# A two-layer recurrent block on one core: the drive of the scan moves from an SBUF ring to PSUM, with three work banks and a new order of items

## The chip, the cores and the metric

The kernel runs on one core of a Trainium2 chip. The metric is the time of one execution on the device, in microseconds (us), and less is better. Five engines run side by side and meet only at semaphores: PE multiplies matrices into PSUM, DVE (VectorE), ACT (ScalarE) and POOL (GpSimd) work on elements, and SP starts transfers. Each engine takes its instructions strictly in order.

## The reference

`x` is 4 sequences of 512 tokens with 128 features. Two layers follow, each of the form `x = x + s * silu(f)`, where `s` is a sequence mixer and `f` a mixture of experts, both fed with the layer norm of `x`.

- Layer 0 mixes with gated attention, `u * (square(relu(q k / 512)) v)`, then a matrix; its experts are a shared one and 8 routed ones, 2 of them picked per token out of 2 of 4 groups.
- Layer 1 mixes with a selective scan; its experts are 8 of width 512, 2 picked per token.

The change touches the scan. For each of 256 channels and 16 states, over the 512 tokens of a sequence:

```python
dA = exp(delta * A);  dBu = delta * u * B      # B: one value per token and state
h[t] = dA[t] * h[t-1] + dBu[t]
y[t] = sum over states of h[t] * C[t]
```

## The kernel before

The order of all work is written out as one list of 550 items, `SCHEDULE`. An item such as `cast.1.3` or `slot_h.20` has a kind and numbers. Each engine walks the same list from the front and issues, for each item, its own part of it; `elif kind == ...` branches hold these parts. So an item that PE cannot start yet also holds back every later item of PE, and the same is so on each engine.

The four sequences go through layer 1's scan one after another (i = 0 to 3). The 256 channels lie as 2 halves of 128 partitions, so one state of one sequence is a tile of 128 x 2 x 512 = 128 x 1024 elements, fp32. One state is one step, 64 in all, and step g (= 16 i + n) consists of three kinds of items:

- `cast.i.n`: PE spreads row B of state n over 128 partitions into one of two PSUM banks, `p_b` (L880); ACT computes `decay = exp(delta * A)` into one of 3 SBUF slots (two instructions, L699); DVE multiplies `du` (= delta * u, SBUF) by `p_b` into a slot of `ring`, an SBUF ring of 8 tiles (L1214). This product is the drive.
- `step.i.n`: DVE scans (L1227), in place in the ring slot, with `decay` as the factor and the slot's drive as the addend; POOL then multiplies the slot by the row of C (L498), which a transfer started by SP has spread over 128 partitions (`cs`, 4 slots).
- `sum.i.n`: for every two states the two products are added (L383: on POOL for i = 0 to 2, on DVE for i = 3), and PE adds the result over all pairs into two PSUM banks, `p_y`, with an identity matrix (L895).

PE may prepare `p_b` for two steps ahead of DVE's product, and DVE's product may run up to three steps ahead of its scan. The ring slot is taken by the product, and given back when PE has read it.

Around the scan lie layer 0 for the next sequence, the routing, and layer 1's experts. Those run as 46 slots of 128 rows (two groups of 23; a group can start when both its sequences are routed): SP loads 578 KB of expert weights and 64 KB of rows per slot, and a slot is `slot_t` (PE transposes, ACT copies, L707), `slot_h` (four matmuls L929, ACT four relu L714) and `slot_y` (four matmuls L936, DVE adds the bias, L1288; SP writes the result out). POOL scatters rows into slots (`scatter`, L510) and gathers them back (`gather.0` to `gather.3`, 8 indirect transfers each, L521); `mix` and `done` (DVE, ACT) end a sequence, `scan_out` (L1235, L1240) ends its scan, `open` lets SP load a group. All matmul results other than `p_b` and `p_y` go through four PSUM banks, `work`, taken in turn: job number n waits until job n - 4 is read out.

PSUM has 8 banks, all of them used: 4 `work`, 2 `p_b`, 2 `p_y`.

Of the kernel before, what the change touches and what calls it, by code (L numbers as in the profile page):

```python
# [88 lines left out]
stats.0.0 norm.0.0 xt.0.0 stats.0.1 stats.0.2 u0.0.0 norm.0.1 norm.0.2 v0.0.0 base.0 sh_gate.0 u0.0.1 v0.0.1  # L89
score.0.0 xt.0.1 score.0.1 score.0.2 sh_up.0 score.0.3 xt.0.2 logits.0.0 stats.0.3 base.1 norm.0.3 attn.0.0  # L90
attn.0.1 logits.0.1 xt.0.3 logits.0.2 sh_out.0 wout.0 logits.0.3 u0.1.0 soft_a.0.0 score.1.0 x1.0 stats.1.0
v0.1.0 v0.1.1 norm.1.0 sh_gate.1 soft_b.0.0 group.0 sh_up.1 group.1 xt.1.0 score.1.1 group.2 u1.0.0 u1.0.1
score.1.2 u0.1.1 rank.0.0.0 score.1.3 base.2 rank.0.0.1 sh_out.1 rank.0.0.2 attn.1.0 rank.0.0.3 rank.0.0.4
# [5 lines left out]
cast.0.12 cast.0.13 step.0.11 step.0.12 pairs.1 base.3 xproj.1 sum.0.6 attn.2.0 cast.0.14 dt.1.0 attn.2.1 dt.1.1
sum.0.7 soft_a.1.0 sum.0.8 sum.0.9 step.0.13 soft_b.1.0 step.0.14 softplus.1 sh_out.2 v0.3.0 cast.0.15 cast.1.0  # L100
wout.2 oct.0 score.3.0 rank.1.0.0 sum.0.10 cast.1.1 sum.0.11 gate1.1.0 u0.3.0 sum.0.12 rank.1.0.1 score.3.1
sum.0.13 step.0.15 step.1.0 rank.1.0.2 rank.1.0.3 score.3.2 sum.0.14 rank.1.0.4 pick.1.0.0 u0.3.1 pick.1.0.1
step.1.1 x1.2 cast.1.2 rank1.0 cast.1.3 v0.3.1 pair_h.0 sum.0.15 step.1.2 stats.1.2 count1.0 score.3.3 step.1.3
route1_slots.0.0 oct.1 gate1.1.1 route1_slots.0.1 scan_out.0 oct.2 sum.1.0 norm.1.2 cast.1.4 attn.3.0 pair_h.1
sum.1.1 sum.1.2 sum.1.3 scatter.0.0 step.1.4 cast.1.5 wo1.0 cast.1.6 step.1.5 oct.3 xt.1.2 pair_h.2 step.1.6
cast.1.7 gate1.2.0 pair_h.3 u1.2.0 sum.1.4 u1.2.1 gate1.2.1 attn.3.1 pair_act.0 sum.1.5 scatter.0.1 sh_gate.3
step.1.7 cast.1.8 cast.1.9 pair_sum.0 logits.1.2 pair_h.4 pair_h.5 pair_h.6 sum.1.6 pair_h.7 sum.1.7 scatter.0.2
u1_sig.2 step.1.8 scatter.0.3 step.1.9 pair_act.1 wout.3 sh_up.3 cast.1.10 cast.1.11 pair_sum.1 step.1.10
step.1.11 xproj.2 sh_out.3 sum.1.8 dt.2.0 x1.3 cast.1.12 cast.1.13 dt.2.1 open.0 stats.1.3 sum.1.9 step.1.12
norm.1.3 step.1.13 softplus.2 cast.1.14 xt.1.3 cast.1.15 slot_t.0 logits.1.3 sum.1.10 slot_t.1 soft_a.1.1  # L110
cast.2.0 slot_h.0 sum.1.11 slot_h.1 sum.1.12 sum.1.13 step.1.14 step.1.15 slot_t.2 soft_b.1.1 rank.1.1.0
cast.2.1 slot_y.0 cast.2.2 slot_t.3 sum.1.14 slot_y.1 slot_h.2 slot_t.4 slot_h.3 slot_t.5 sum.1.15 step.2.0
step.2.1 step.2.2 cast.2.3 slot_y.2 slot_y.3 cast.2.4 step.2.3 slot_h.4 slot_t.6 slot_h.5 slot_t.7 rank.1.1.1
cast.2.5 slot_y.4 slot_h.6 scan_out.1 slot_y.5 sum.2.0 slot_t.8 slot_h.7 slot_y.6 cast.2.6 slot_h.8 sum.2.1
sum.2.2 sum.2.3 step.2.4 rank.1.1.2 step.2.5 step.2.6 sum.2.4 slot_t.9 slot_t.10 cast.2.7 slot_y.7 cast.2.8
step.2.7 slot_h.9 slot_y.8 slot_t.11 slot_h.10 step.2.8 slot_t.12 cast.2.9 rank.1.1.3 slot_y.9 slot_h.11
slot_t.13 rank.1.1.4 step.2.9 slot_y.10 slot_h.12 pick.1.1.0 slot_t.14 cast.2.10 wo1.1 pick.1.1.1 rank1.1
count1.1 slot_y.11 slot_h.13 route1_slots.1.0 slot_t.15 cast.2.11 route1_slots.1.1 slot_y.12 u1.3.0 slot_h.14
sum.2.5 sum.2.6 u1.3.1 slot_t.16 slot_y.13 slot_h.15 sum.2.7 cast.2.12 u1_sig.3 sum.2.8 gate1.3.0 scatter.1.0
slot_t.17 slot_y.14 slot_h.16 sum.2.9 slot_y.15 slot_t.18 slot_h.17 slot_y.16 slot_h.18 scatter.1.1 slot_t.19  # L120
scatter.1.2 slot_t.20 step.2.10 cast.2.13 slot_y.17 slot_y.18 sum.2.10 step.2.11 step.2.12 step.2.13 slot_h.19
slot_t.21 xproj.3 slot_h.20 slot_t.22 slot_y.19 slot_h.21 cast.2.14 slot_y.20 slot_h.22 dt.3.0 slot_y.21
slot_y.22 scatter.1.3 open.1 cast.2.15 dt.3.1 sum.2.11 softplus.3 sum.2.12 sum.2.13 step.2.14 step.2.15 cast.3.0
# [5 lines left out]
slot_h.33 sum.3.4 slot_h.34 step.3.8 slot_t.35 gather.1.0 cast.3.9 slot_y.33 slot_t.36 slot_y.34 slot_h.35
slot_h.36 sum.3.5 step.3.9 sum.3.6 cast.3.10 slot_t.37 slot_y.35 slot_y.36 slot_t.38 slot_h.37 slot_h.38  # L130
slot_t.39 sum.3.7 step.3.10 sum.3.8 slot_t.40 cast.3.11 slot_y.37 slot_h.39 slot_y.38 slot_t.41 cast.3.12
slot_h.40 step.3.11 slot_t.42 slot_y.39 slot_h.41 slot_y.40 cast.3.13 slot_t.43 step.3.12 slot_h.42 step.3.13
slot_y.41 slot_t.44 cast.3.14 slot_h.43 slot_y.42 slot_t.45 cast.3.15 step.3.14 slot_h.44 slot_y.43 step.3.15
# [25 lines left out]
def build(nc, x, pack_a, pack_b, pack_h, cols, rows, experts, out, slot_in, slot_out, c_rows):  # L159
# [11 lines left out]
    with ExitStack() as ctx:  # L171
# [771 lines left out]
        def _(dve):  # L943
# [34 lines left out]
            for item in order:  # L978
# [384 lines left out]
```

## Time and profile before

| What | Value |
|---|---|
| time, median of 3 runs | 560.63 us (559.55 to 561.1) |
| span of the profiled execution | 558.9 us |
| around its span, so that its own time agrees with the median | 1.7 us |
| busy share: DVE, PE, POOL, ACT | 89%, 66%, 62%, 51% |
| first scan starts, last scan ends | 73.6 us, 525.4 us |
| HBM traffic | 111 GB/s over the span |

The profiled execution has no separate time of its own beside its span; it is taken as span plus 1.7 us, which is the median of the runs. Each row of the profile names a line of the kernel, the tiles written and read, their shape, how often the instruction ran, and its busy time. Busy means from start to end of an instruction; an instruction that has started and can't go on is busy too. So a row whose longest is far above its shortest, at equal shape, tells of something that held it.

### The profile page before, as it was taken

Reading aid. Unit: us, or ns where it says so; the run is one execution under the profiler, and the core shown is the slowest. Engines: PE = TensorE matmul, PEld = TensorE weight load, DVE = VectorE, ACT = ScalarE, POOL = GpSimd, SP = SyncE. Lnnn points to the kernel's source line nnn. Section 1 sums busy time; section 2 is a strip of 40 time slices with the busy share of each in tenths; the row PEclk is TensorE's granted clock in tenths of the full one; section 3 lists DMA queues with packets and bytes.
Section 4 is the critical chain, followed back from the end, with each engine's and each line's share of the span. In section 5 each row is a group of like instructions: output and inputs, shape, how many; then the busy total and the mean of one; then the engine's idle time right before and its main releaser. Section 6 shows DMA issues by size and latency. Waiting matters only on the chain.

```text
span 558.9 us, 5817 instructions
## 1 busy us (share of the span) xinstructions
PE 367.7 (66%) x1654; PEld 240.4 (43%) x1654; DVE 495.3 (89%) x550; ACT 285.2 (51%) x556; POOL 344.8 (62%) x178
## 2 busy tenths in 40 slices
PE   4898924575774566798357656678744889494462
PEld 2474312332241322455235455566621677384332
DVE  3459899999999999999999999995976889988975
ACT  2849783538524836555644443346713746364131
POOL 3000045565846458489967786458794899888673
PEclk9999967687976888989757789689958869798795
DMA  8700201110201111111190465555618477786032
GB/s 234 222 1 1 79 19 38 38 56 20 59 19 38 38 34 38 42 39 38 56 307 21 148 188 162 162 153 175 241 56 262 132 222 244 220 273 209 19 85 61
DMA packets 42095, 62.16 MB, mean 111 GB/s; under 512 B 4688, under 2 KB 26448, under 8 KB 42064
## 3 DMA queue, kind: packets, MB, share of 16 engines
q1 hardware_dynamic: 39648, 56.97, 32.7%
q0 software_dynamic: 2048, 4.20, 2.4%
q10 hardware_dynamic: 368, 0.63, 0.6%
q8 instruction: 13, 0.21, 0.2%
q14 instruction: 18, 0.15, 0.1%
HBM read 52.47 MB, written 9.31 MB: 111 GB/s over the span
## 4 chain that ended last, share of the span: by engine, by line
POOL 23%; DVE 21%; issue 18%; PE 3%; DMA 2%; SPq 1%; POOLq 0%; ACT 0%; DVEq 0%
POOL ring L498 10%; DVE ring L1227 8%; POOL sq L521 4%; POOL uv L521 3%; POOL slot_in L510 3%; POOL ring L383 3%; DVE ring L1214 3%; DMA slot_out<-region 2%; PE p_y L895 1%; DVE u L1179 1%; DVE cmp_a L961 1%; PE work L838 1%; DVE X L1047 1%; DVE cmp_a L1267 1%; DMA uv<-slot_out,pos 0%
## 5 line engine op out<-in xcount | busy, mean ns | idle before, releaser
L498 POOL TENSOR_TENSOR ring<-ring,cs 128x1024 f32<-128x1024 f32 x64 | 191.1, 3001 | 178.8 <-DVE ring L1227 178.7
L1227 DVE TENSOR_TENSOR_SCAN ring<-decay,ring 128x1024 f32<-128x1024 f32 x64 | 185.4, 2920 | 0.4
L895 PE MATMUL p_y<-ring,ident 128*128 128x512 f32 x128 | 75.5, 730 | 39.2 <-POOL ring L383 23.9
L699 ACT ACTIVATE decay<-delta,neg_a 128x511 f32<-128x511 f32 x128 | 84.3, 719 | 14.7 <-DVE ring L1227 12.0
L1214 DVE TENSOR_TENSOR ring<-du,p_b 128x1024 f32<-128x1024 f32 x64 | 76.4, 1210 | 3.4 <-PE p_b L880 2.9
L543 ACT ACT_TABLE_LOAD x40 | 51.3, 1283 | 48.4 <-DVE sq L1297 14.1
L383 POOL TENSOR_TENSOR ring<-ring 128x1024 f32<-128x1024 f32 x24 | 62.0, 2597 | 0.4
L895 PEld LDWEIGHTS p_y<-ring,ident 128*128 128x128 f32 x128 | 28.3, 237 | 73.7 <-POOL ring L383 28.8
L510 POOL DMA_INDIRECT slot_in<-XN,pos x32 | 43.8, 1370 | 15.7 <-issue 8.4
L880 PE MATMUL p_b<-bcs,pick_state 96*128 96x512 bf16 x64 | 27.5, 445 | 32.0 <-DVE ring L1214 32.0
L714 ACT ACTIVATE region<-work,region 128x128 f32<-128x128 f32 x108 | 30.6, 372 | 35.0 <-PE work L929 35.0
L929 PE MATMUL work<-region 128*128 128x128 f32 x216 | 34.2, 312 | 11.2 <-DVE region L1288 8.6
L929 PEld LDWEIGHTS work<-region 128*128 128x128 f32 x216 | 31.9, 224 | 14.6 <-DVE region L1288 9.8
L936 PE MATMUL work<-region 128*128 128x128 f32 x216 | 33.0, 304 | 4.9 <-DVE region L1288 4.7
L936 PEld LDWEIGHTS work<-region 128*128 128x128 f32 x216 | 31.0, 218 | 8.1 <-DVE region L1288 6.0
L786 PE MATMUL work<-sq,uv 128*128 128x512 f32 x64 | 30.7, 628 | 5.0 <-DVE region L1153 3.7
L929 PE MATMUL work<-region,early 128*128 128x128 f32 x152 | 24.1, 311 | 14.7 <-DVE region L1288 14.7
L714 ACT ACTIVATE region<-work,early 128x128 f32<-128x128 f32 x76 | 21.6, 374 | 23.9 <-PE work L929 23.8
L1179 DVE SCALAR_TENSOR_TENSOR u<-upad,col,u 128x512 f32<-128x512 f32 x24 | 28.6, 1202 | 1.9 <-ACT u L646 1.3
L929 PEld LDWEIGHTS work<-region,early 128*128 128x128 f32 x152 | 22.5, 223 | 16.4 <-DVE region L1288 15.7
L764 PE MATMUL work<-XNT,wa 128*128 128x512 f32 x40 | 24.1, 701 | 5.7 <-DVE lg L1006 3.1
L707 ACT ACTIVATE region<-work 128x128 f32<-128x128 f32 x46 | 12.9, 287 | 26.9 <-PE work L923 26.9
(180 smaller groups left out, 669.2 us busy)
## 6 DMA issues: line engine op xcount, KB each, us to landing
cs<-c_rows SPq DMA_DIRECT2D x64, 256.0 KB, 3.3
region<-experts SPq DMA_DIRECT2D x27, 578.0 KB, 4.8
early<-experts SPq DMA_DIRECT2D x19, 578.0 KB, 4.6
slot_in<-region SPq DMA_DIRECT2D x2, 1472.0 KB, 16.0
region<-slot_in SPq DMA_DIRECT2D x46, 64.0 KB, 3.8
slot_out<-region SPq DMA_DIRECT2D x46, 64.0 KB
X<-x SPq DMA_DIRECT2D x4, 256.0 KB, 9.5
out<-X SPq DMA_DIRECT2D x4, 256.0 KB, 2.3
```

Of the source, the lines that this page charges most:

```text
L383: eng.tensor_tensor(ring[:, g % N_RING], ring[:, g % N_RING], ring[:, (g - 1) % N_RING], ALU.add)\
L498: pool.tensor_tensor(ring[:, g % N_RING], ring[:, g % N_RING], c, ALU.mult)\
L510: pool.indirect_dma_start(slot_in[g].rearrange("s p d -> (s p) d"), bass.IndirectOffsetOnAxis(ap=pos[:, k, t:t + 1], axis=0), XN[:, t, :], ...
L521: pool.indirect_dma_start(yk[k][:, t, :], None, slot_out[g].rearrange("s p d -> (s p) d"), bass.IndirectOffsetOnAxis(ap=pos[:, k, t:t + 1] ...
L543: act.preload_act_table_set(name)
L699: ins = act.activation(decay[:, g % N_DA, h, 1:S], delta[:, i % 2, h, 1:S], ACT.Exp, scale=neg_a[:, h, n:n + 1])
L714: ins = act.activation(hT[m % 2][:, c, :], bank(item)[:, c * P:(c + 1) * P], ACT.Relu, bias=wst[m % N_W][:, X_B1 + c:X_B1 + c + 1])
L895: ins = pe.matmul(p_y[h][:, :], ident[:, :], ring[:, g % N_RING, h, :], start=(n <= 1 and (i in PAIRED or n == 0)), stop=(n == NS - 1))
L929: ins = pe.matmul(dst[:, c * P:(c + 1) * P], wst[m % N_W][:, X_W1 + c * P:X_W1 + (c + 1) * P], xgT[m % 2], start=True, stop=True)
L936: ins = pe.matmul(dst[:, 0:D], hT[m % 2][:, c, :], wst[m % N_W][:, X_W2 + c * D:X_W2 + (c + 1) * D], start=(c == 0), stop=(c == HC - 1))
L1214: dve.tensor_tensor(ring[:, g % N_RING], du[:, i % 2], p_b[g % 2][:, :].unsqueeze(1).broadcast_to([P, HV, S]), ALU.mult)\
L1227: dve.tensor_tensor_scan(flat, decay[:, g % N_DA].rearrange("p h t -> p (h t)"), flat, 0.0, ALU.mult, ALU.add).then_inc(state_ready, 1)
```

## The change

The product `du * B` no longer goes into a ring slot but into `drive`, one tile of 128 x 1024 in PSUM (two banks). The scan reads `decay` from SBUF and the drive from PSUM, and writes the ring slot. PSUM's two further banks come from `work` (4 to 3) and `p_b` (2 to 1). With one `drive`, the product of step g waits for scan g - 1; with one `p_b`, PE's spreading of step g waits for the product of step g - 1. The wait for a free ring slot moves from the product to the scan. Two waits are added around `rank1` and `count1`, which share a buffer and may now come in another order. All 550 items stay, in a new order.

```diff
-BANKS = 4
+BANKS = 3
...
-        p_b = [ctx.enter_context(nc.psum_tensor(f"p_b{n}", [P, S], F32)) for n in range(2)]
+        p_b = ctx.enter_context(nc.psum_tensor("p_b", [P, S], F32))
+        drive = ctx.enter_context(nc.psum_tensor("drive", [P, HV, S], F32))
...
# PE, cast
-                    if g >= 2:
-                        pe.wait_ge(drive_ready, g - 1)
-                    pe.matmul(p_b[g % 2][:, :], pick_state[:, n:n + 1].broadcast_to([3 * 2 * NS, P]),
+                    if g >= 1:
+                        pe.wait_ge(drive_ready, g)
+                    pe.matmul(p_b[:, :], pick_state[:, n:n + 1].broadcast_to([3 * 2 * NS, P]),
                               bcs[:, i % 2, :], start=True, stop=True).then_inc(b_cast, 1)
...
# PE, count1
+                    pe.wait_ge(picked_ready, item[1] + 2)
...
# DVE, pick
-                            wait_filled(dve, ("count1", g - 1))
+                            wait_filled(dve, ("rank1", g - 1), ("count1", g - 1))
...
# DVE, cast
                     dve.wait_ge(b_cast, g + 1)
+                    if g >= 1:
+                        dve.wait_ge(state_ready, g)
+                    dve.tensor_tensor(drive[:, :, :], du[:, i % 2],
+                                      p_b[:, :].unsqueeze(1).broadcast_to([P, HV, S]), ALU.mult)\
+                        .then_inc(drive_ready, 1)
-                    last = g - N_RING
...
-                    dve.tensor_tensor(ring[:, g % N_RING], du[:, i % 2],
-                                      p_b[g % 2][:, :].unsqueeze(1).broadcast_to([P, HV, S]), ALU.mult)\
-                        .then_inc(drive_ready, 1)
...
# DVE, step: after decay_ready and drive_ready
+                    last = g - N_RING
+                    if last >= 0:
+                        if last // NS in PAIRED and last % 2 == 0:
+                            dve.wait_ge(paired, pairs_upto(last + 1))
+                        else:
+                            dve.wait_ge(summed, sums_upto(last))
-                    flat = ring[:, g % N_RING].rearrange("p h t -> p (h t)")
-                    dve.tensor_tensor_scan(flat, decay[:, g % N_DA].rearrange("p h t -> p (h t)"), flat, 0.0,
+                    dve.tensor_tensor_scan(ring[:, g % N_RING].rearrange("p h t -> p (h t)"),
+                                           decay[:, g % N_DA].rearrange("p h t -> p (h t)"),
+                                           drive[:, :, :].rearrange("p h t -> p (h t)"), 0.0,
                                            ALU.mult, ALU.add).then_inc(state_ready, 1)
```

Of the order, two stretches, before (-) and after (+). Before, casts and steps come in bunches; after, each step stands between its cast and the next:

```diff
-cast.0.0 cast.0.1 step.0.0 score.2.0 wout.1 gate1.0.1 logits.1.0 step.0.1 x1.1 cast.0.2 cast.0.3 cast.0.4
+cast.0.0 x1.1 step.0.0 cast.0.1 step.0.1 cast.0.2 step.0.2 gate1.0.1 cast.0.3 score.2.0 sum.0.1 step.0.3
...
-slot_t.28 slot_h.27 slot_t.29 cast.3.5 slot_y.26 slot_y.27 gather.0.0 slot_h.28 scan_out.2 slot_t.30 slot_h.29
+slot_h.36 cast.3.9 slot_h.37 slot_y.36 slot_t.38 sum.3.5 sum.3.6 sum.3.7 step.3.9 cast.3.10 step.3.10 gather.1.0
```

`gather.0` moves from behind the 52nd step to behind the 56th, `gather.1` from behind the 57th to behind the 59th; `open.1` (the second group's loads) from behind the 46th to behind the 45th.

## Rows read from the trace of the kernel before

**Rows 1.** Busy time of each engine in two stretches (us, x instructions).
```profile
70.00:177.00 107.00, 57.28 (x169) 28.34 (x168) 106.22 (x81) 53.23 (x75) 64.73 (x21) 0.76 0.12 37
290.00:370.00 80.00, 52.85 (x285) 42.97 (x284) 79.52 (x58) 33.27 (x93) 57.67 (x20) 0.78 0.49 147
```

**Rows 2.** Single lines: duration in ns, min/median/max, first and last start.
```profile
L1227 DVE TENSOR_TENSOR_SCAN ring<-decay,ring x64: 2253/2283/8482, 73.6 to 521.0; 128x1024 f32<-128x1024 f32 x64
L1214 DVE TENSOR_TENSOR ring<-du,p_b x64: 1186/1211/1223, 71.3 to 515.7; 128x1024 f32<-128x1024 f32 x64
L498 POOL TENSOR_TENSOR ring<-ring,cs x64: 2334/2373/4384, 75.9 to 525.5; 128x1024 f32<-128x1024 f32 x64
L1179 DVE SCALAR_TENSOR_TENSOR u<-upad,col,u x24: 739/752/2948, 50.1 to 381.0; 128x512 f32<-128x512 f32 x24
L1235 DVE SCALAR_TENSOR_TENSOR u<-u,col,p_y x8: 736/742/743, 218.0 to 544.9; 128x512 f32<-128x512 f32 x8
L991 DVE TENSOR_SCALAR veps<-mv x8: 169/170/7053, 5.4 to 276.6; 128x4 f32<-128x4 f32 x8
L880 PE MATMUL p_b<-bcs,pick_state x64: 376/382/635, 68.0 to 514.8; 96*128 96x512 bf16 x64
```

**Rows 3.** Groups by line: busy us, mean ns of one, idle time before.
```profile
L1227 DVE TENSOR_TENSOR_SCAN ring<-decay,ring 128x1024 f32<-128x1024 f32 x64 | 185.4, 2920 | 0.4
L1179 DVE SCALAR_TENSOR_TENSOR u<-upad,col,u 128x512 f32<-128x512 f32 x24 | 28.6, 1202 | 1.9 <-ACT u L646 1.3
L991 DVE TENSOR_SCALAR veps<-mv 128x4 f32<-128x4 f32 x8 | 10.4, 1299 | 0.3
L498 POOL TENSOR_TENSOR ring<-ring,cs 128x1024 f32<-128x1024 f32 x64 | 191.1, 3001 | 178.8 <-DVE ring L1227 178.7
```

**Rows 4.** Timeline of DVE and POOL at 521 us: start us, us, engine, line.
```profile
520.97 2.34 POOL L498 TENSOR_TENSOR ring<-ring,cs 128x1024 f32<-128x1024 f32 x1 [2.23 <-DVE ring L1227]
525.53 2.34 POOL L498 TENSOR_TENSOR ring<-ring,cs 128x1024 f32<-128x1024 f32 x1 [2.23 <-DVE ring L1227]
...
520.99 4.46 DVE L1227 TENSOR_TENSOR_SCAN ring<-decay,ring 128x1024 f32<-128x1024 f32 x1
```

**Rows 5.** The same timeline at 274 us.
```profile
274.39 6.94 POOL L498 TENSOR_TENSOR ring<-ring,cs 128x1024 f32<-128x1024 f32 x3
281.29 2.33 POOL L383 TENSOR_TENSOR ring<-ring 128x1024 f32<-128x1024 f32 x1
...
276.61 7.05 DVE L991 TENSOR_SCALAR veps<-mv 128x4 f32<-128x4 f32 x1
283.57 2.28 DVE L1227 TENSOR_TENSOR_SCAN ring<-decay,ring 128x1024 f32<-128x1024 f32 x1
```

**Rows 6.** DVE's timeline at 291 us: the second waits for the first.
```profile
291.02 1.20 DVE L1200 SCALAR_TENSOR_TENSOR delta<-delta,du 128x1024 f32<-128x1024 f32 x1
292.25 3.25 DVE L1202 TENSOR_TENSOR du<-delta,u 128x1024 f32<-128x1024 f32 x1
```

**Rows 7.** Waits: who for whom, us in total, times, longest.
```profile
PE p_b L880 <- DVE ring L1214: 32.0, 9, 11.0
...
PE work L929 <- DVE region L1288: 23.3, 7, 7.8
...
DVE region L1288 <- PE work L936: 12.6, 7, 3.2
```

**Rows 8.** Scans (L1227) by stretch: DVE busy us (x instructions).
```profile
70.00:177.00 107.00, 40.16 (x15) 0.76 0.12 37
177.00:290.00 113.00, 34.65 (x15) 0.82 0.20 66
```

**Rows 9.** POOL's timeline in the tail: gather.0's first and last, two of gather.3.
```profile
456.23 1.01 POOL L521 DMA_INDIRECT sq<-slot_out,pos  x1
...
469.89 1.88 POOL L521 DMA_INDIRECT uv<-slot_out,pos  x1 [0.30 <-issue]
...
541.41 0.94 POOL L521 DMA_INDIRECT uv<-slot_out,pos  x1 [0.30 <-issue]
542.65 0.94 POOL L521 DMA_INDIRECT sq<-slot_out,pos  x1 [0.30 <-issue]
```

More of the change, by code:

```diff
@@ L88 @@
 SCHEDULE = """
[L89 to L93, printed above, removed]
@@ L99 @@
[L99 to L103, printed above, removed]
@@ L104 @@
[L104 to L123, printed above, removed]
@@ L129 @@
[L129 to L133, printed above, removed]
@@ L134 @@
-slot_h.45 slot_y.44 slot_y.45 sum.3.9 sum.3.10 gather.2.0 sum.3.11 sum.3.12 mix.0 mix.1 done.0 sum.3.13 sum.3.14
-gate1.3.1 sum.3.15 done.1 mix.2 scan_out.3 wo1.2 gather.3.0 done.2 wo1.3 mix.3 done.3
+stats.0.0 xt.0.0 norm.0.0 stats.0.1 base.0 u0.0.0 sh_gate.0 v0.0.0 norm.0.1 score.0.0 v0.0.1 u0.0.1 xt.0.1
+stats.0.2 sh_up.0 logits.0.0 score.0.1 norm.0.2 score.0.2 score.0.3 stats.0.3 xt.0.2 attn.0.0 norm.0.3 attn.0.1
+xt.0.3 base.1 logits.0.1 wout.0 x1.0 sh_out.0 logits.0.2 logits.0.3 u0.1.0 soft_a.0.0 score.1.0 stats.1.0 v0.1.0
@@ new lines @@
+sum.0.0 v0.1.1 norm.1.0 sh_gate.1 soft_b.0.0 xt.1.0 score.1.1 group.0 group.1 sh_up.1 group.2 u1.0.0 u1.0.1
+rank.0.0.0 rank.0.0.1 rank.0.0.2 u0.1.1 score.1.2 rank.0.0.3 score.1.3 rank.0.0.4 sh_out.1 gate1.0.0 u1_sig.0
+pick.0.0.0 attn.1.0 base.2 pick.0.0.1 xproj.0 dt.0.0 dt.0.1 count0 pairs.0 attn.1.1 softplus.0 sh_gate.2 wout.1
+cast.0.0 x1.1 step.0.0 cast.0.1 step.0.1 cast.0.2 step.0.2 gate1.0.1 cast.0.3 score.2.0 sum.0.1 step.0.3
+stats.1.1 cast.0.4 logits.1.0 sum.0.2 sum.0.3 step.0.4 norm.1.1 cast.0.5 step.0.5 xt.1.1 cast.0.6 step.0.6
@@ new lines @@
+cast.0.7 step.0.7 score.2.1 logits.1.1 pair_in cast.0.8 u1.1.0 u1.1.1 u0.2.0 soft_a.1.0 step.0.8 score.2.2
+cast.0.9 sum.0.4 v0.2.0 v0.2.1 score.2.3 sum.0.5 step.0.9 sum.0.6 pairs.1 cast.0.10 step.0.10 base.3 u0.2.1
+sh_up.2 attn.2.0 u1_sig.1 cast.0.11 soft_b.1.0 rank.1.0.0 xproj.1 sum.0.7 rank.1.0.1 step.0.11 dt.1.0 sum.0.8
+rank.1.0.2 cast.0.12 dt.1.1 step.0.12 cast.0.13 step.0.13 attn.2.1 cast.0.14 v0.3.0 sh_out.2 score.3.0 sum.0.9
+step.0.14 rank.1.0.3 sum.0.10 cast.0.15 oct.0 rank.1.0.4 wout.2 pick.1.0.0 x1.2 sum.0.11 softplus.1 step.0.15
@@ new lines @@
+pair_sum.0 u1_sig.2 pair_h.5 sum.1.4 wout.3 pair_h.6 cast.1.8 pair_h.7 sh_up.3 sum.1.5 sum.1.6 sum.1.7 step.1.8
+sum.1.8 pair_act.1 scatter.0.1 cast.1.9 step.1.9 xproj.2 pair_sum.1 dt.2.0 cast.1.10 sh_out.3 sum.1.9
+scatter.0.2 sum.1.10 step.1.10 x1.3 cast.1.11 dt.2.1 step.1.11 cast.1.12 open.0 stats.1.3 sum.1.11 scatter.0.3
+step.1.12 softplus.2 norm.1.3 cast.1.13 step.1.13 xt.1.3 cast.1.14 logits.1.3 step.1.14 slot_t.0 slot_h.0
+soft_a.1.1 slot_t.1 cast.1.15 sum.1.12 slot_t.2 slot_y.0 slot_h.1 slot_h.2 sum.1.13 step.1.15 sum.1.14
@@ new lines @@
+soft_b.1.1 slot_t.3 cast.2.0 slot_y.1 slot_t.4 slot_h.3 sum.1.15 sum.2.0 step.2.0 rank.1.1.0 cast.2.1 slot_y.2
+step.2.1 cast.2.2 step.2.2 slot_t.5 slot_t.6 slot_y.3 slot_h.4 cast.2.3 slot_h.5 slot_t.7 slot_y.4 slot_t.8
+slot_h.6 sum.2.1 step.2.3 scan_out.1 sum.2.2 rank.1.1.1 slot_y.5 cast.2.4 slot_h.7 slot_y.6 slot_h.8 sum.2.3
+slot_t.9 step.2.4 sum.2.4 rank.1.1.2 cast.2.5 slot_y.7 slot_t.10 slot_h.9 step.2.5 slot_t.11 cast.2.6 step.2.6
+rank.1.1.3 slot_y.8 slot_h.10 cast.2.7 slot_y.9 slot_y.10 slot_t.12 slot_h.11 slot_h.12 slot_t.13 sum.2.5
@@ new lines @@
+step.2.7 rank.1.1.4 cast.2.8 wo1.1 slot_t.14 sum.2.6 pick.1.1.0 slot_y.11 sum.2.7 step.2.8 pick.1.1.1 rank1.1
+cast.2.9 count1.1 slot_h.13 slot_y.12 route1_slots.1.0 route1_slots.1.1 scatter.1.0 u1.3.0 u1.3.1 slot_t.15
+slot_h.14 scatter.1.1 slot_t.16 slot_y.13 slot_h.15 sum.2.8 step.2.9 cast.2.10 gate1.3.0 slot_y.14 step.2.10
+u1_sig.3 slot_t.17 slot_y.15 cast.2.11 step.2.11 slot_h.16 slot_t.18 slot_h.17 slot_t.19 slot_y.16 slot_h.18
+slot_y.17 cast.2.12 slot_t.20 slot_y.18 slot_h.19 xproj.3 slot_y.19 sum.2.9 sum.2.10 sum.2.11 scatter.1.2
@@ new lines @@
+slot_t.21 slot_h.20 scatter.1.3 step.2.12 cast.2.13 slot_t.22 open.1 slot_h.21 slot_y.20 step.2.13 slot_y.21
+cast.2.14 sum.2.12 dt.3.0 slot_h.22 dt.3.1 step.2.14 slot_y.22 cast.2.15 sum.2.13 step.2.15 softplus.3 slot_t.23
+cast.3.0 slot_h.23 slot_t.24 sum.2.14 step.3.0 cast.3.1 slot_h.24 slot_y.23 slot_t.25 slot_h.25 step.3.1
+slot_t.26 slot_y.24 cast.3.2 slot_t.27 slot_t.28 step.3.2 slot_h.26 slot_y.25 slot_h.27 slot_t.29 slot_y.26
+slot_h.28 cast.3.3 slot_y.27 slot_h.29 slot_t.30 sum.2.15 step.3.3 slot_y.28 cast.3.4 slot_h.30 step.3.4
@@ new lines @@
+slot_y.29 slot_t.31 cast.3.5 slot_h.31 slot_t.32 slot_y.30 step.3.5 slot_h.32 slot_t.33 cast.3.6 sum.3.0
+scan_out.2 slot_y.31 slot_t.34 slot_y.32 slot_t.35 slot_h.33 slot_h.34 sum.3.1 sum.3.2 sum.3.3 step.3.6 cast.3.7
+slot_y.33 slot_t.36 slot_h.35 step.3.7 cast.3.8 sum.3.4 slot_y.34 gather.0.0 slot_y.35 slot_t.37 step.3.8
+slot_h.36 cast.3.9 slot_h.37 slot_y.36 slot_t.38 sum.3.5 sum.3.6 sum.3.7 step.3.9 cast.3.10 step.3.10 gather.1.0
+slot_t.39 slot_h.38 slot_y.37 slot_t.40 slot_y.38 cast.3.11 slot_h.39 step.3.11 slot_h.40 slot_t.41 cast.3.12
@@ L136 @@
+slot_y.39 slot_t.42 slot_h.41 step.3.12 slot_t.43 slot_y.40 sum.3.8 cast.3.13 slot_t.44 slot_h.42 slot_y.41
+slot_h.43 sum.3.9 step.3.13 cast.3.14 slot_t.45 step.3.14 slot_y.42 slot_h.44 cast.3.15 slot_y.43 slot_h.45
+step.3.15 slot_y.44 sum.3.10 slot_y.45 gather.2.0 wo1.2 gate1.3.1 mix.0 sum.3.11 sum.3.12 sum.3.13 sum.3.14
+sum.3.15 done.0 mix.1 done.1 mix.2 scan_out.3 done.2 mix.3 wo1.3 done.3 gather.3.0
 """
```

18 lines of the change are left out of this document (5 added, 13 removed).

## The prediction, made before the changed kernel was seen

> **What bounds the kernel now.** I read the busy time by stretch first, then the single lines with their shortest and longest, then the timelines of DVE and POOL side by side. By stretch, DVE is busy 106.2 of 107 us between 70 and 177, and 79.5 of 80 between 290 and 370 [rows 1]; POOL and PE are well below. So from the first scan on, DVE's own stream sets the pace. But its busy time is not all work. The scan takes 2.28 us in the median and up to 8.48 [rows 2]; its mean is 2.92 [rows 3]. The product L1214, of the same 128 x 1024 elements and on the same engine, stays within 1.19 to 1.22 us over all 64 [rows 2]. What differs is where the operands lie: the scan reads two tiles in SBUF, the product one in SBUF and one in PSUM.
>
> The timeline tells what stretches the scan. At 520.97 POOL starts a product L498 of 2.34 us; the scan recorded from 520.99 takes 4.46, that is the rest of POOL's instruction plus 2.28 or less of its own [rows 4]. Another case shows that the hold can outlast one instruction: a DVE instruction on 4 columns, 0.17 us otherwise, is recorded at 276.61 and ends at 283.66, just behind the fourth of a run of POOL's instructions, 274.39 to 283.62 [rows 5]. It goes the other way too: POOL's product has a median of 2.37 and a mean of 3.00 [rows 2, 3]. So DVE instructions of some kinds and POOL instructions exclude each other, and a scan costs more whenever POOL is at work.
>
> **The change, part by part.** All terms are against the profiled execution, 558.9 us of span and 1.7 around it, which is the median.
>
> *The scan leaves the exclusion.* After the change it reads one tile in SBUF and one in PSUM, as L1214 does, which is never stretched. 64 x 2.283 = 146.1 us instead of 185.4 [rows 2, 3]: -39.3 us. It lies on the bounding engine, so I count it whole. From below the gain is 0, if a scan is held for another reason than its operands; above, -41.2 with the shortest scan for all. PSUM as a source costs DVE nothing that I can see: L1235, with one input in PSUM, has 0.742 us, and L1179, with both in SBUF, 0.739 at its shortest, at equal shape [rows 2].
>
> The Trainium skill speaks against this term (VectorE: DVE Perf Modes, section on the TRN2 errata): it gives a VectorE instruction a fixed part of 120 cycles with a PSUM source and 58 with an SBUF source. By it, as an estimate, the 62 cycles at 0.96 GHz would add 0.065 us to each scan, 4 us in all; the two lines just named show no such difference, and the sum goes by them.
>
> *The product writes to PSUM.* No DVE instruction of the trace does. From below: 64 times 0.025 us less (the shortest L1214 instead of the median), -1.6. From above: if reading and writing PSUM took turns, an element would need two passes, and the nearest row with about twice L1214's time for equal elements is the scan: 2.28 - 1.21 = 1.07, times 64, +68. I take 0: L1214 is nearest by operation and shape.
>
> *Hand-offs within DVE.* With one `drive` tile a scan waits for its product and the next product for that scan. A dependent pair shows a gap of 0.03 us (L1200 ends at 292.22, L1202 starts at 292.25) [rows 6]; an independent pair overlaps by 0.09 (L991 ends at 283.66, the scan starts at 283.57) [rows 5]. So a dependence costs about 0.11. In the new order 27 scans stand right behind their product on DVE and 23 products right behind a scan; in the old, one pair was dependent. 50 x 0.11 = +5.5 us; between 0 and 14 (all 128). The scan's moved wait for a ring slot I cost at nothing: the slot was given back eight steps earlier, and PE's and POOL's sums lie fewer than six steps behind in the new order.
>
> *What stays in the exclusion.* Other DVE instructions are stretched as well: L1179 by 28.6 - 24 x 0.739 = 10.9 us, L991 by 9.0 [rows 2, 3], and some twenty lines more; I estimate 60 to 70 in all from their means. They collide when they follow a scan, because POOL's product then starts. Counted from the two orders: 26 steps of the old have such an item right behind the scan with no product between, 31 of the new; at some 1.5 us each (40 us of such stretch over 26) that is +7.7. Against it, POOL loses its own 191.1 - 64 x 2.373 = 39.2 us of being held [rows 2, 3], and runs of POOL's instructions such as the one at 274 arise because it has fallen behind. I let the two cancel: 0, between -20 and +20.
>
> *One `p_b` bank, three work banks.* PE's spreading of step g now waits for the product of step g - 1, and behind it on PE wait the slots' matmuls, layer 0's and the sums, and behind those ACT's copies and DVE's adds. The spreading itself (0.38 us) [rows 2] hides beside the scan of 2.28. What shrinks is PE's lead. PE already waited 32.0 us for this product with two banks, a sign that it runs ahead, and 23.3 us for DVE to read out a slot, while DVE waited 12.6 us for PE's slots [rows 7]. I take that last wait to grow by half, +6, and +1 for the rest; below 0 (PE's lead suffices); above, both waits of PE turn over to DVE for half their sum, +28.
>
> *The new order.* The first 70 us have no scan; three banks and other places of layer 0's items there I cost at 0 (-3 to +5). SP's queue keeps its loads behind the same items: C's rows with the steps, weights with `slot_y`; `open.1` is one step earlier, which can only help the second group's rows. In the tail, POOL gets `gather.0` and `gather.1` between the 56th product and the last. Unhindered one indirect transfer takes 1.25 us of POOL (541.41 to 542.65) [rows 9], so 16 take 20 us, and eight products 19: 39 us. DVE needs for these eight steps 8 x (1.21 + 2.28 + 0.11) = 28.8, and three pair sums and ten slot adds besides. POOL may end up to 10 us later than DVE; less these others I take +4 (-5 to +8; below, because `gather.0` alone took 15.5 us, 456.23 to 471.77, while scans held it [rows 9]). `gather.2`, `gather.3` and the end are as before.
>
> Sum: -39.3 + 0 + 5.5 + 0 + 7 + 4 = -22.8. 560.6 - 22.8 = **538 us**. Its own range, with each small term at half its bounds, is 524 to 549.
>
> **The rivals.**
>
> *More is freed.* If POOL no longer falls behind, half of the other stretch goes too: 65 / 2 = 32 us less, some 506 to 520, centre 510. For it: POOL held for 39 us, and the 7.05 us on a 4-column instruction. Against: in the new order more steps have a colliding item right behind the scan.
>
> *Given back behind 290 us.* In the first 30 scans only 74.8 - 30 x 2.283 = 6.3 us are stretch [rows 8]; the other 33 lie where the slots run, on PE, ACT and three banks. If the slots' chain is late there, most of the 33 turns into DVE's waits: 560.6 - 6.3 - (1/4 of 33) + 5.5 = 552, between 548 and 562. For it: DVE's 12.6 us of waiting for PE's slots with four banks. Against: PE is busy 52.9 of 80 us.
>
> *Slower: lock-step on `p_b`.* If what PE has to do between two spreadings outlasts DVE's work between two products, DVE waits at each. If PE reaches a spreading one slot's matmuls late, some 1.25 us by estimate (four, each a little under L880's 0.38 us [rows 2]); in the 34 steps behind 290 us that is 42 us, so 538 - 7 + 42 = 573. It decides from 22.8 + 7 = 30 us on, 0.9 us for each of these steps. For it: only one step of lead is left. Against: PE's 32 us of waiting for the products.
>
> *Slower: two passes.* Were the product into PSUM to take 2.28 us, the time would be 538 + 68 = 606; it decides at 22.8 / 64 = 0.36 us per product. Nothing in the trace speaks for it but that no row shows it.
>
> *It doesn't do what it says.* If a scan with one PSUM operand is still held by POOL, only the costs remain: 538 + 39 = 577. Against it stand 64 products that are never held.
>
> **How the numbers follow.** The forecast has 0.59, more freed 0.13, given back 0.17 (0.04 of it within 0.3%), lock-step 0.06, two passes 0.03, no effect on the hold 0.02. About 0.3%, or 1.7 us, is what a measurement of this kernel can tell from no change. So faster 0.59 + 0.13 + 0.13 = 0.85, same 0.04, slower 0.11. The range is 509 to 560: left out are the slower cases (0.11), about half of the larger gain (0.06) and the end of the given-back case above 560 (0.02), 0.19 together.
>
> **What would show it.** The scan's line right: longest near its median, its busy time at 146 to 150 us. The product's line: median near 1.21, else its term is wrong. POOL's products near 2.37 on the mean beside scans. DVE's waits for PE in `p_b` and at L1288: over 20 us in all and the two-bank term is too small. DVE's busy time near 455 of some 536; if it is far below 440 more was freed, if DVE's idle time exceeds 90 us the gain was given back. The other stretched lines (L1179, L991) tell the term that I set to zero.

## The result, and the profile after

The changed kernel takes 502.90 us (501.49 to 503.45, 4 runs) against 560.87 (559.55 to 561.65): a ratio of 0.897, 95% interval 0.895 to 0.899. The forecast was 538 us with a range of 509 to 560. The direction was right; the gain is 58 us and not 22.8, and the time lies below the range.

The profile's first part, the engines' busy time in the changed kernel:

```profile
span 499.8 us, 5837 instructions
PE 366.9 (73%) x1654; PEld 233.1 (47%) x1654; DVE 415.4 (83%) x550; ACT 291.6 (58%) x561; POOL 285.3 (57%) x178
```

DVE was busy 495.3 us of a span of 558.9 before; now 415.4 of 499.8. So DVE's busy time fell by 79.9 us and its idle time rose from 63.6 to 84.4, by 20.8. The difference, 59.1, is the whole change of the span. The single lines say where the 79.9 come from (duration in ns, min/median/max, first and last start):

```profile
L1230 DVE TENSOR_TENSOR_SCAN ring<-decay,drive x64: 2274/2286/2289, 73.3 to 458.2; 128x1024 f32<-128x1024 f32 x64
L1212 DVE TENSOR_TENSOR drive<-du,p_b x64: 1214/1229/1230, 70.7 to 456.9; 128x1024 f32<-128x1024 f32 x64
L499 POOL TENSOR_TENSOR ring<-ring,cs x64: 2329/2357/4318, 75.6 to 464.8; 128x1024 f32<-128x1024 f32 x64
L1181 DVE SCALAR_TENSOR_TENSOR u<-upad,col,u x24: 726/752/753, 49.0 to 340.6; 128x512 f32<-128x512 f32 x24
L993 DVE TENSOR_SCALAR veps<-mv x8: 170/172/2309, 5.5 to 255.8; 128x4 f32<-128x4 f32 x8
```

These answer to [rows 2]. The scan's longest fell from 8.48 us to 2.29: no scan is held any more. L1181 (L1179 before), with a longest of 2.95 before, is never held now; L993, a line of 4 columns, still is, by up to 2.1 us. The groups (busy us, mean ns, idle time before them) give the sums, against [rows 3]:

```profile
L1230 DVE TENSOR_TENSOR_SCAN ring<-decay,drive 128x1024 f32<-128x1024 f32 x64 | 146.1, 2283 | 5.3 <-ACT decay L700 2.8
L1212 DVE TENSOR_TENSOR drive<-du,p_b 128x1024 f32<-128x1024 f32 x64 | 78.5, 1227 | 20.5 <-PE p_b L881 18.0
L499 POOL TENSOR_TENSOR ring<-ring,cs 128x1024 f32<-128x1024 f32 x64 | 155.1, 2430 | 182.8 <-DVE ring L1230 177.1
```

Scans 185.4 to 146.1, -39.3; products 76.4 to 78.5, +2.1; so all the rest of DVE 233.5 to 190.8, -42.7. That rest is where the unforeseen gain lies: instructions that the change does not touch.

DVE's waits for others (in all, times, longest) answer to [rows 7]:

```profile
DVE drive L1212 <- PE p_b L881: 18.0, 11, 4.0
DVE sq L1299 <- DMA uv<-slot_out,pos: 9.1, 2, 4.9
DVE uv L1038 <- PE work L787: 6.1, 4, 2.9
...
DVE region L1293 <- PE work L938: 5.3, 8, 1.6
```

The wait for `p_b` grew (2.9 before), and the wait for the slots fell (12.6 before). What PE did before one of these waits, the longest (start us, us, engine, line):

```profile
414.19 3.62 PE L931 MATMUL work<-region 128*128 128x128 f32 x16
417.60 4.67 PE L896 MATMUL p_y<-ring,ident 128*128 128x512 f32 x8
422.11 0.38 PE L881 MATMUL p_b<-bcs,pick_state 96*128 96x512 bf16 x1
```

The product before had ended at 411.10, so the bank was free; PE came to the spreading only after 16 matmuls of slots and 8 of sums. It is the same at all 11 waits: the product before had been over for 3 to 11 us, and PE started the spreading without a pause behind other matmuls, at nine of them those of a sum. The sums in turn wait for POOL:

```profile
PE p_y L896 <- POOL ring L384: 28.1, 14, 6.8
```

### The profile page after: what moved, and what is told of

Its sections match the earlier page's. It is cut to its first block and busy times, and to the rows that moved or that the text cites. A ratio compares the mean times of both kernels' runs of the same rounds, so it can differ in the third digit from the quotient of the medians.

```text
span 499.8 us, 5837 instructions
## 1 busy us (share of the span) xinstructions
PE 366.9 (73%) x1654; PEld 233.1 (47%) x1654; DVE 415.4 (83%) x550; ACT 291.6 (58%) x561; POOL 285.3 (57%) x178
## 5 line engine op out<-in xcount | busy, mean ns | idle before, releaser
L499 POOL TENSOR_TENSOR ring<-ring,cs 128x1024 f32<-128x1024 f32 x64 | 155.1, 2430 | 182.8 <-DVE ring L1230 177.1
L1230 DVE TENSOR_TENSOR_SCAN ring<-decay,drive 128x1024 f32<-128x1024 f32 x64 | 146.1, 2283 | 5.3 <-ACT decay L700 2.8
L1212 DVE TENSOR_TENSOR drive<-du,p_b 128x1024 f32<-128x1024 f32 x64 | 78.5, 1227 | 20.5 <-PE p_b L881 18.0
L700 ACT ACTIVATE decay<-delta,neg_a 128x511 f32<-128x511 f32 x128 | 84.9, 725 | 2.8 <-DVE du L1204 2.6
L544 ACT ACT_TABLE_LOAD x45 | 57.7, 1283 | 35.7 <-PE work L855 10.2
L896 PEld LDWEIGHTS p_y<-ring,ident 128*128 128x128 f32 x128 | 26.6, 228 | 76.6 <-POOL ring L384 38.4
L384 POOL TENSOR_TENSOR ring<-ring 128x1024 f32<-128x1024 f32 x24 | 57.3, 2394 | 0.6
L881 PE MATMUL p_b<-bcs,pick_state 96*128 96x512 bf16 x64 | 27.4, 428 | 20.2 <-DVE drive L1212 20.1
L511 POOL DMA_INDIRECT slot_in<-XN,pos x32 | 33.5, 1047 | 11.9 <-issue 8.7
L931 PE MATMUL work<-region 128*128 128x128 f32 x216 | 32.0, 297 | 1.5 <-ACT region L708 1.3
L931 PEld LDWEIGHTS work<-region 128*128 128x128 f32 x216 | 29.3, 210 | 4.0 <-ACT region L708 2.0
L938 PE MATMUL work<-region 128*128 128x128 f32 x216 | 29.2, 278 | 2.0 <-ACT region L708 0.7
L938 PEld LDWEIGHTS work<-region 128*128 128x128 f32 x216 | 27.0, 192 | 6.9 <-ACT region L715 2.5
L715 ACT ACTIVATE region<-work,early 128x128 f32<-128x128 f32 x76 | 21.7, 373 | 12.6 <-PE work L931 12.5
L938 PE MATMUL work<-early,region 128*128 128x128 f32 x152 | 23.8, 306 | 6.4 <-ACT region L715 2.6
L938 PEld LDWEIGHTS work<-early,region 128*128 128x128 f32 x152 | 21.2, 213 | 9.7 <-ACT region L715 3.5
```

The source lines that it names most:

```text
L384: eng.tensor_tensor(ring[:, g % N_RING], ring[:, g % N_RING], ring[:, (g - 1) % N_RING], ALU.add)\
L499: pool.tensor_tensor(ring[:, g % N_RING], ring[:, g % N_RING], c, ALU.mult)\
L511: pool.indirect_dma_start(slot_in[g].rearrange("s p d -> (s p) d"), bass.IndirectOffsetOnAxis(ap=pos[:, k, t:t + 1], axis=0), XN[:, t, :], ...
L544: act.preload_act_table_set(name)
L700: ins = act.activation(decay[:, g % N_DA, h, 1:S], delta[:, i % 2, h, 1:S], ACT.Exp, scale=neg_a[:, h, n:n + 1])
L715: ins = act.activation(hT[m % 2][:, c, :], bank(item)[:, c * P:(c + 1) * P], ACT.Relu, bias=wst[m % N_W][:, X_B1 + c:X_B1 + c + 1])
```

## The experiments

Two theories on the 42.7 us were set against each other. A: while scans hold POOL, POOL runs late and is still at work when other DVE instructions come; scans outside the exclusion end that. B: the new order puts those instructions where POOL rests. All kernels below are compared by one table, worked out from the page of each: scans and products (the drive) are their groups' busy time, the rest is DVE's busy time less both, idle is the span less DVE's busy time.

```
kernel                                      time    span   DVE busy  scans  products  rest   idle
before                                      560.87  558.9  495.3     185.4  76.4      233.5   63.6
changed                                     502.90  499.8  415.4     146.1  78.5      190.8   84.4
e1 new order alone                          565.66  563.7  464.1     192.6  77.4      194.1   99.6
e2 changed, drive back in the ring          563.03  559.7  471.0     195.6  77.9      197.5   88.7
e3 changed, old order (casts moved)         569.03  563.8  439.8     146.1  78.6      215.1  124.0
e7 as e3, two p_b banks                     564.63  558.9  443.6     146.1  78.6      218.9  115.3
e8 as e3, four work banks                   553.50  553.8  444.3     146.1  78.6      219.6  109.5
e4 changed, two p_b banks                   507.27  505.5  417.9     146.1  78.5      193.3   87.6
e5 changed, four work banks                 499.16  497.8  415.8     146.1  78.5      191.2   82.0
e6 changed, POOL's products cut short       478.54  475.1  390.2     146.1  78.5      165.6   84.9
changed, again                              504.06  503.7  415.5     146.1  78.5      190.9   88.2
e9 changed, without L993                    501.18  495.9  404.0     146.1  78.5      179.4   91.9
```

### e1: the new order alone

```diff
 # the kernel before, with
-SCHEDULE = """ the old order """
+SCHEDULE = """ the order of the changed kernel """
+                    pe.wait_ge(picked_ready, item[1] + 2)            # count1
-                            wait_filled(dve, ("count1", g - 1))
+                            wait_filled(dve, ("rank1", g - 1), ("count1", g - 1))
```

> The kernel before with the new order of items alone (drive in the ring slot, 4 work banks, 2 p_b banks). Theory A, the scans' hold makes POOL fall behind and that is what stretches the other DVE instructions: the order alone brings little, scans are stretched by 35 us or more and the other DVE lines by 55 to 75 us as before, time 550 to 575. Theory B, the new order puts the colliding DVE instructions where POOL rests: the other lines fall to 25 to 40 us of stretch, scans stay stretched, time 515 to 535.

Measured: 565.66 us, ratio to before 1.012 (1.007 to 1.016). The new order by itself makes the kernel slightly slower. The rest of DVE falls from 233.5 to 194.1 us, as B said; but the scans' busy time is 7 us longer than before, and DVE idles 36 us more, which neither theory had. A was right on the time and wrong on the rest, B the other way round.

### e2: the changed kernel with the drive in the ring

```diff
-                    dve.tensor_tensor(drive[:, :, :], du[:, i % 2],
+                    # (the wait for the ring slot stands here again)
+                    dve.tensor_tensor(ring[:, g % N_RING], du[:, i % 2],
...
-                                           drive[:, :, :].rearrange("p h t -> p (h t)"), 0.0,
+                                           ring[:, g % N_RING].rearrange("p h t -> p (h t)"), 0.0,
```

> The changed kernel with the drive back in the ring slot and nothing else undone (new order, 3 work banks, 1 p_b bank, product waits for the scan before it; the wait for a ring slot stands before the product again). It isolates where the scan reads its drive. Theory A (hold of the scans makes POOL late): scans stretched by about 39 us and the other lines back at 55 to 75 us, time 555 to 585. Theory B (order): scans stretched by about 39, the others as in the changed kernel (25 to 35), time 535 to 548.

Measured: 563.03 us, 1.008 (1.005 to 1.010) of before. So with order, banks and hand-offs all in place, the place of the drive alone is worth 60 us: 563.0 against 502.9 (by the ratios, 1.008 and 0.897, 0.110 of the time). The scans are held by 195.6 - 146.1 = 49.5 us, more than the 39.3 before the change; the rest falls by another 6.7 when the drive goes to PSUM. In the spans the two kernels differ by 59.9 us: 49.5 on the scans, 6.7 on the rest and 4.3 of idle time, less 0.6 on the products. In e2, 32 of the 64 scans take more than 2.4 us (20 before the change). The scan's line in e2:

```profile
L1229 DVE TENSOR_TENSOR_SCAN ring<-decay,ring x64: 2277/2484/11977, 74.7 to 512.7; 128x1024 f32<-128x1024 f32 x64
```

Its timeline shows one way in which scans are held in the new order. First DVE, then POOL, of e2, while nothing but steps runs (start us, us, engine, line):

```profile
78.40 3.15 DVE L1229 TENSOR_TENSOR_SCAN ring<-decay,ring 128x1024 f32<-128x1024 f32 x1
81.66 1.22 DVE L1217 TENSOR_TENSOR ring<-du,p_b 128x1024 f32<-128x1024 f32 x1
82.98 3.15 DVE L1229 TENSOR_TENSOR_SCAN ring<-decay,ring 128x1024 f32<-128x1024 f32 x1
86.24 1.22 DVE L1217 TENSOR_TENSOR ring<-du,p_b 128x1024 f32<-128x1024 f32 x1
...
77.06 2.35 POOL L498 TENSOR_TENSOR ring<-ring,cs 128x1024 f32<-128x1024 f32 x1 [70.58 <-DVE ring L1229]
81.64 2.35 POOL L498 TENSOR_TENSOR ring<-ring,cs 128x1024 f32<-128x1024 f32 x1 [2.23 <-DVE ring L1229]
```

and of the changed kernel:

```profile
76.99 2.29 DVE L1230 TENSOR_TENSOR_SCAN ring<-decay,drive 128x1024 f32<-128x1024 f32 x1
79.38 1.23 DVE L1212 TENSOR_TENSOR drive<-du,p_b 128x1024 f32<-128x1024 f32 x1
80.72 2.29 DVE L1230 TENSOR_TENSOR_SCAN ring<-decay,drive 128x1024 f32<-128x1024 f32 x1
83.11 1.23 DVE L1212 TENSOR_TENSOR drive<-du,p_b 128x1024 f32<-128x1024 f32 x1
...
79.36 2.34 POOL L499 TENSOR_TENSOR ring<-ring,cs 128x1024 f32<-128x1024 f32 x1 [1.37 <-DVE ring L1230]
83.08 2.35 POOL L499 TENSOR_TENSOR ring<-ring,cs 128x1024 f32<-128x1024 f32 x1 [1.38 <-DVE ring L1230]
```

In both, POOL starts its product when a scan ends, at 81.64 and at 79.36. In e2 the next scan begins 1.34 us later, while POOL has a microsecond left, and takes 3.15 us; in the changed kernel it takes 2.29 beside the same POOL instruction. From scan to scan it is 4.58 us in e2 and 3.73 in the changed kernel, 0.85 less. Not every step pays this: half of e2's scans are not held, the other 32 by 1.5 us on the mean, the longest by 9.7.

### e3: the changed kernel with the old order

```diff
 # each cast of the old order that came too early stands right behind the step before it
-cast.0.0 cast.0.1 step.0.0 score.2.0 wout.1 gate1.0.1 logits.1.0 step.0.1 x1.1 cast.0.2 cast.0.3 cast.0.4
+cast.0.0 step.0.0 cast.0.1 score.2.0 wout.1 gate1.0.1 logits.1.0 step.0.1 x1.1 cast.0.2 score.2.1
```

> The changed kernel with the old order of items, of which only the casts are moved (each behind the step before it, since there is one drive tile). Theory A: the other lines' stretch stays near 25 to 40 us, scans unstretched, time 500 to 520. Theory B: their stretch is 55 to 75 us as before the change, time 530 to 545.

Measured: 569.03 us, 1.018 (1.016 to 1.020) of before. Both theories were far off. The scans do lose their 39.3 us and the rest 18.4, but DVE idles 124.0 us, 60 more than before the change. The trace names what it waits for: 25.1 us at `p_b`, 24.4 at the slots' matmuls; and PE in turn waits 77.0 us for DVE's products. This looks like the lock-step of the slower rival, but the bank is not what DVE waits for: at all ten of DVE's waits for `p_b` the product before had been over for 4 to 18 us when PE began to spread, straight behind other matmuls, at nine of them those of a sum.

### e7 and e8: one bank more for the old order

Both halves of the sum over states go into one `p_y` bank, which is not what is to be computed but leaves all work in place; the free bank goes to `p_b` (e7) or to `work` (e8).

```diff
-        p_y = [ctx.enter_context(nc.psum_tensor(f"p_y{h}", [P, S], F32)) for h in range(HV)]
+        p_y = [ctx.enter_context(nc.psum_tensor("p_y0", [P, S], F32))] * HV
 # e7: two p_b banks, and PE's wait one step further back;   e8:
-BANKS = 3
+BANKS = 4
```

> The kernel of e3 (old order, casts moved, drive in PSUM) with two p_b banks; both halves of the sum over states go into one p_y bank and are added together, which leaves the sum wrong and all work the same. Theory lock-step: in the old order PE waits 77 us for the product in its p_b wait, and what stands behind it on PE reaches DVE late (25 us at p_b, 24 us at the slots); with a second bank PE's waits fall under 30 us, DVE's idle time by 25 us or more, time 530 to 548. Rival: the old order is simply too short between PE's item and DVE's for any number of banks, the time stays at 560 to 572.

> The kernel of e3 with four work banks instead (both halves of the sum in one p_y bank, as in e7). If the third bank was what the old order lacked: DVE's 24 us of waiting for the slots' matmuls falls to under 12 and the time to 545 to 558. If it is p_b that holds PE: no change, 562 to 572.

Measured: e7 564.63 us (1.012 of before, 1.009 to 1.014), e8 553.50 (0.989, 0.986 to 0.991). With a second `p_b` bank PE's wait for the products falls from 77.0 to 24.9 us, DVE's for `p_b` from 25.1 to 22.8 only, and the time by 4 us: that PE waits does not mean that DVE waits for it. The single bank is not what makes e3 slow. The fourth work bank gives 15.5 us; DVE's wait for the slots' matmuls falls from 24.4 to 16.3 (under 12 was expected). e8 against e5, which differ in the order alone, is 553.5 against 499.2: 54 us. Of the 56.0 in the spans, the rest of DVE is 28.4 and its idle time 27.5. What in the old order makes that idle time was not taken apart further.

### e4 and e5: one bank more for the changed kernel

The same edits on the changed kernel with its own order.

> The changed kernel with two p_b banks as before the change. To have a bank for it, both halves of the sum over states go into one p_y bank (the two halves are added together, which is not what is to be computed; PE's and DVE's work stays the same). If PE's short lead costs what DVE waits for p_b, 18.0 us in 11 waits, these fall to under 5 us and the time by 10 to 18 us, to 485 to 493. Rival: DVE would be late for something else anyway, and the time falls by less than 4 us.

> The changed kernel with four work banks as before the change; the bank comes from p_y in the same way (both halves of the sum over states go into one bank and are added together). If three banks cost what I put down for them, the time falls by 5 to 10 us. Rival: three are enough, since DVE's waits for the slots' matmuls fell from 12.6 to about 5 us, and the time stays within 2 us of the changed kernel's.

Measured: e4 507.27 us at the median, but one run at 498.46 and one at 511.49, so wide a spread that no verdict stands on the time. What let one run reach 498.46 is not known. The trace is of a run of 507.25 us: PE's wait for the product falls from 20.1 to 8.0 us, and DVE's wait for `p_b` does not fall (21.1 against 18.0); its 11 waits stand at the same steps as in the changed kernel. DVE waits there because PE's own queue brings the spreading late, not because the one bank is taken. e5: 499.16 us, ratio to before 0.893 (0.890 to 0.895), against 0.897 (0.895 to 0.899) and, in another comparison, 0.901 (0.899 to 0.903) of the changed kernel: the lost work bank costs some 2 to 5 us. That is between the two expectations, and the intervals touch in the first comparison.

### e6: POOL's products cut short

```diff
-                    pool.tensor_tensor(ring[:, g % N_RING], ring[:, g % N_RING], c, ALU.mult)\
+                    pool.tensor_tensor(ring[:, g % N_RING, 0, 0:8], ring[:, g % N_RING, 0, 0:8],
+                                       cs[:, g % N_CS, 0:8], ALU.mult).then_inc(prod_ready, 1)
```

POOL multiplies 8 columns of each ring slot and leaves out the other 1016.

> The changed kernel with POOL's 64 products cut to 8 columns of the first half (the rest of the product with C is left out of the computation). If what stretch is left on the other DVE lines (about 30 us) comes from POOL's products, it falls below 12 us, what the pair sums and the indirect transfers leave, and the time falls by 10 to 30 us to 473 to 493. If it comes from the sums and indirect transfers, it stays above 20 us and the time changes only as far as POOL was on the path of the end (0 to 12 us).

Measured: 478.54 us, 0.855 (0.851 to 0.859). The rest of DVE falls from 190.8 to 165.6, by 25.2, and the span by 24.7; idle time stays (84.4, 84.9). So POOL's products still cost the changed kernel 25 us on DVE, through lines such as these two (of the changed kernel, then of e6, where the first has shrunk to 4.1 us and the second to 8.9):

```profile
L993 DVE TENSOR_SCALAR veps<-mv 128x4 f32<-128x4 f32 x8 | 6.5, 815 | 0.3
L998 DVE TENSOR_SCALAR XN<-X,mv,rstd 128x128 f32<-128x128 f32 x32 | 15.6, 550 | 2.0 <-ACT rstd L564 2.0
```

```profile
L992 DVE TENSOR_SCALAR veps<-mv 128x4 f32<-128x4 f32 x8 | 4.1, 508 | 0.3
L997 DVE TENSOR_SCALAR XN<-X,mv,rstd 128x128 f32<-128x128 f32 x32 | 8.9, 341 | 2.0 <-ACT rstd L563 2.0
```

Both read one tensor in SBUF (L998 with two columns of factors beside it), so having one such operand does not by itself keep an instruction out of the exclusion. The Trainium skill has that distinction (SBUF — State Buffer, section Who interferes with whom): with at most one SBUF input a VectorE instruction keeps clear of GpSimd unless it runs in a two-port mode, which `tensor_scalar` can enter, and with two it contends with GpSimd instructions that read SBUF. The traces agree: the scan with one input in PSUM is never held (2.29 us at the longest), with both in SBUF it is (11.98 in e2), and a `tensor_scalar` is (L993, 2.31 instead of 0.17).

### e9: one colliding instruction less

L993 is removed; ACT adds epsilon as the bias of its logarithm, from a column of `veps` that is set once at the start.

```diff
-                    dve.tensor_scalar(veps[:, tiles(i)], mv[:, tiles(i), 1], EPS, None, ALU.add).then_inc(var_ready, 1)
+                    ins.then_inc(var_ready, 1)
...
-                    link(act.activation(rstd[:, tiles(i)], veps[:, tiles(i)], ACT.Ln))
+                    link(act.activation(rstd[:, tiles(i)], mv[:, tiles(i), 1], ACT.Ln, bias=veps[:, 0:1]))
```

> The changed kernel without the DVE instruction L993 (variance plus epsilon, 4 columns, 8 times, 6.5 us of which 5.2 are waiting for POOL): ACT adds epsilon as the bias of its logarithm. If a colliding instruction on DVE's path costs its whole recorded time, the time falls by 4 to 7 us, to 496 to 499. If the next colliding instruction takes over its wait (POOL is still at work when it starts), by less than 2 us.

> The changed kernel itself, on the chip of the next one, for comparison: 501 to 504 us.

Measured side by side: 501.18 us (ratio to before 0.897, 0.894 to 0.900) against 504.06 (0.901, 0.899 to 0.903) for the changed kernel again. The rest of DVE fell by 11.5 us, more than the instruction's 6.5; 2.7 of it are at L998 behind it, which met POOL less (15.6 to 12.9 us). DVE's idle time rose by 3.7. The medians differ by 2.9 us, between the two expectations, and the intervals of the ratios just overlap: a gain is likely and not shown. The changed kernel again came out at the upper end of what was expected of it, 504.06 for 501 to 504.

## Why the prediction was wrong

*The scan leaves the exclusion, -39.3.* Right to the digit against the kernel before: 185.4 to 146.1. But as a part of the whole it was too small, because in the new order more scans collide (32 of 64 in e2, 20 before): there the same term is 49.5. The median of the scan went from 2.283 to 2.286 us. The 0.065 us per scan that were worked out from the Trainium skill (VectorE: DVE Perf Modes, section on the TRN2 errata) do not show in it.

*The product writes to PSUM, 0.* It takes 1.227 us instead of 1.210 on the mean, 1.1 us in all; the other 1.0 of the +2.1 is that products no longer stand back to back and overlap. The two passes of one rival did not come.

*What stays in the exclusion, 0.* This is the step that failed: it measured -42.7 us, more than the scans' own term. I let more meeting places in the new order (+7.7) cancel against POOL running late less often, with 20 either way. e2 splits the term: 36.0 of it come with the new order and its hand-offs while scans are still held by POOL (233.5 to 197.5), 6.7 more with the drive in PSUM. So theory B is right on most of it. The split hangs on which comes first: with the drive in PSUM and the old order the rest falls by 18.4 (e3), and the order then takes 24.3. My count of steps with a colliding item behind them (26 against 31) had the wrong sign, because it counted neighbours in the list and not whether POOL is still at work when they come. One line shows this directly, first DVE and POOL before the change, then after:

```profile
115.23 9.80 DVE L1179 SCALAR_TENSOR_TENSOR u<-upad,col,u 128x512 f32<-128x512 f32 x5
115.30 2.88 POOL L498 TENSOR_TENSOR ring<-ring,cs 128x1024 f32<-128x1024 f32 x1 [2.23 <-DVE ring L1227]
118.13 5.57 POOL L383 TENSOR_TENSOR ring<-ring 128x1024 f32<-128x1024 f32 x2
...
336.81 4.56 DVE L1181 SCALAR_TENSOR_TENSOR u<-upad,col,u 128x512 f32<-128x512 f32 x6
337.18 1.25 POOL L511 DMA_INDIRECT slot_in<-XN,pos  x1 [3.19 <-DVE pos L1286]
```

Before, six of the 24 take 1.3 us or more, and each of the six runs beside a product or a sum of POOL. In e2 and in the changed kernel none of the 24 meets one: 15 run beside nothing of POOL, 9 beside indirect transfers, which do not stretch them (17.7 us for all 24, 28.6 before). For the other lines the cause is less plain. The order before has bunches of steps: 19 scans follow right behind another scan, and [rows 5] shows three products and a sum of POOL in a row behind one; in the new order a product of DVE stands between any two scans. But this is so in e3 too, where the rest is still 215.1. Why the new order takes more off those lines than e3 does is not shown.

*Hand-offs, +5.5; one `p_b` and three work banks, +7; tail, +4.* 16.5 together, and DVE's idle time grew by 20.8: near as a sum, and in part by luck, since the parts came out otherwise. A hand-off costs more than the 0.11 us that I took: in the changed kernel a product ends at 80.61 and its scan starts at 80.72, a gap of 0.11, where independent instructions overlapped by 0.09 [rows 5], so 0.2, or some 10 us by estimate for the 50 pairs; part of it is overlap that is lost, and shows as busy time. The +7 had DVE's wait for the slots grow by half; it fell from 12.6 to 5.3, and the wait for `p_b` grew by 15.1, +7.8 for both. The cause of that wait is PE's queue and not the single bank (e4); the lost work bank costs 2 to 5 us. In the tail DVE's wait for the gathers rose from 3.7 to 9.1.

*The rivals.* More is freed (centre 510, 0.13) was nearest, though 502.9 lies below it too, and for a reason other than mine: it rested on POOL no longer being late, and the order did most of it. Given back behind 290 us did not come: DVE's wait for the slots fell, and its idle time stayed under 90 us. Lock-step on `p_b` did not come; in e3 PE does wait 77 us for the products, but two banks take 52 us off that wait and 4 off the time (e7), so it is not what makes the old order slow. That a scan with one PSUM operand is still held is refuted by 64 scans within 15 ns of each other.

*What I did not see at all* is that the parts depend on one another. With the drive in the ring, the new order gains nothing (560.9 to 563.0 in e2); with the old order, the drive in PSUM gains nothing (569.0 in e3); together they gain 58 us. In e2 the order, with its banks and hand-offs, takes 36 us off the rest of DVE and gives them back as 10 us on the scans, 1.5 on the products and 25 of idle time. In e3 the PSUM drive takes 57.7 us off scans and rest, less 2.2 on the products, and gives 60 back as idle time. I costed the order as a list of small moves, each against the old surroundings, and not as what the new buffers need.

## What to carry to other kernels

Where two engines exclude each other, the instruction that you can move out of the exclusion (here by one operand in PSUM) is worth what it would lose in the new order, not what it loses in the old (here 60 us against the 39 forecast): measure it with everything else already changed. A change of buffers and the order that goes with it are one change; each alone can be slower than neither (by 1.2% in e1 and 1.8% in e3). A wait for a buffer is a cost only if someone waits for the one who waits: the second bank took 52 us off PE's wait at `p_b` and 4 off the time.

## What the runs showed of the hardware

- A DVE product that reads one input from PSUM and writes to PSUM takes 1.227 us for 1024 columns, against 1.209 with an SBUF output (e1); a scan with one input in PSUM the same 2.28 as with both in SBUF, unhindered.
- A held DVE instruction can wait for far more than one POOL instruction: a scan of 2.28 us was recorded with 11.98 in e2, from 512.71 on; the last of four POOL products in a row ended at 522.53.
- POOL's indirect transfers did not hold the two-input instructions that were looked at: nine of L1181 beside them took 0.73 to 0.75 us in the changed kernel, and the scans of e2 that met only the end of one took 2.28 to 2.29.
- POOL's own products got faster, a mean of 2.43 us against 3.00. This is not the scans' leaving alone: with scans still held it is 2.47 in e1 and 2.45 in e2.
